# Linear attention in one block of instructions, and the rotation's sum on VectorE

## What was changed

The two blocks of the linear attention become one. The second group of four tiles gets banks of its own, so that no product waits for the gelus of the first group; the query and key gelus get a semaphore ahead of the value gelu; the absolute value of the softplus moves from ScalarE (`Abs`, then `Exp` with scale -1) to VectorE (the smaller of x and -x). In the transformers the sum of the rotation's two parts moves from GpSimd to VectorE, and all tables of steps, of every engine, are set anew; of these the diff shows those of GpSimd and of VectorE in the first transformer.

```diff
 STEPS = {
-    8: ([0, 19, 35, 47, 70, 83, 106, 159, 225, 244, 279, 295, 317, 348, 369, 384],
-        [288, 312, 361, 433, 568, 600, 615, 648]),
-    5: ([0, 17, 42, 62, 100, 227, 256, 294, 310, 338],
-        [164, 214, 251, 417, 456, 490]),
+    8: ([0, 18, 35, 54, 74, 92, 110, 166, 245, 268, 305, 321, 342, 377, 396, 414],
+        [287, 304, 366, 440, 614, 626, 660, 691]),
+    5: ([0, 23, 54, 81, 132, 306, 334, 386, 410, 438],
+        [190, 267, 290, 520, 580, 601]),
 }
 
...
-            def rotated_sum(g):
-                pool_wait("rotated", at(g))
-                nc.gpsimd.tensor_tensor(f.rot_c[:, g % 2], f.rot_c[:, g % 2], f.rot_s[:, g % 2],
-                                        ALU.add).then_inc(sem["rot_summed"], 1)
-
             def scale_qk(g):
                 pool_wait("rnorm_ready", at(g))
...
                 8: [
-                    (items, 185, norms), (items, 193, scale_qk), (groups, 0, low), (groups, 15, add_bias),
-                    (items, 181, clamp), (items, 229, scale_probs_1), (items, 178, rotated_sum),
-                    (groups, 13, rstd), (items, 233, scale_probs_0)],
+                    (items, 183, scale_qk), (groups, 15, rstd), (items, 221, scale_probs_1), (groups, 0, low),
+                    (groups, 30, add_bias), (items, 223, scale_probs_0), (items, 172, norms),
+                    (items, 168, clamp)],
                 5: [
-                    (groups, 63, add_bias), (items, 69, clamp), (items, 139, scale_probs_0), (items, 75, norms),
-                    (groups, 36, rstd), (items, 63, rotated_sum), (items, 79, scale_qk),
-                    (items, 131, scale_probs_1), (groups, 23, low)],
+                    (items, 39, clamp), (groups, 89, add_bias), (items, 127, scale_probs_0), (groups, 19, rstd),
+                    (groups, 0, low), (items, 40, norms), (items, 54, scale_qk), (items, 112, scale_probs_1)],
...
+
+            def rotated_sum(g):
+                dve_wait("rotated", at(g))
+                nc.vector.tensor_tensor(f.rot_c[:, g % 2], f.rot_c[:, g % 2], f.rot_s[:, g % 2],
+                                        ALU.add).then_inc(sem["rot_summed"], 1)
 
             def kT(g):
...
-                    (items, 144, hT), (groups, 15, normalise), (items, 206, mask_and_max_0), (groups, 21, hnT),
-                    (items, 210, invert_sums_1), (items, 159, rotate), (items, 221, invert_sums_0),
-                    (groups, 79, output), (items, 193, kT), (items, 261, update), (groups, 54, gate),
-                    (items, 168, sum_squares), (groups, 0, stats), (items, 203, mask_and_max_1)],
+                    (items, 166, rotate), (groups, 36, hnT), (groups, 16, stats), (groups, 81, gate),
+                    (items, 220, invert_sums_1), (items, 263, update), (groups, 27, normalise),
+                    (items, 174, rotated_sum), (items, 226, invert_sums_0), (items, 212, mask_and_max_0),
+                    (items, 173, sum_squares), (items, 199, kT), (items, 143, hT), (items, 206, mask_and_max_1),
+                    (groups, 92, output)],
                 5: [
-                    (groups, 20, hnT), (groups, 42, gate), (items, 0, hT), (groups, 1, stats), (items, 61, kT),
...
+    def banks(i):
+
+        return ((mem.bank12[:, 0:512], mem.bank12[:, 512:1024], mem.bank3[:, :], mem.bank45[:, 0:512]),
+                (mem.bank67[:, 0:512], mem.bank67[:, 512:1024], mem.bank0[:, :], mem.bank45[:, 512:1024]))[i]
+
+    def linear_banks(i):
+        return (mem.bank12, mem.bank67)[i]
 
     with nc.Block() as block:
 
@@ -844,85 +853,21 @@
...
+                nc.vector.tensor_tensor(a.g_in[:, i], banks(i)[3].rearrange("p (n c) -> p n c", c=P),
                                         a.bias_row[:, 0].unsqueeze(1).to_broadcast([P, GROUP, P]),
                                         ALU.add).then_inc(sem["a_g_in_ready"], 1)
 
-            run_steps(NG, 1, [(0, xT), (-1, normalise), (1, g_in)], ahead=1)
-
...
-            run_steps(NG, 1, [(1, gelus)])
-
...
-            pe.wait_ge(*a_loaded)
-            run_steps(NG, 1, [(0, transposes), (1, products)])
-
-    with nc.Block() as block:
-
-        @block.vector
-        def _(dve):
             def linear(i):
                 dve.wait_ge(sem["a_lin_done"], i + 1)
-                nc.vector.tensor_tensor(a.lin[:, i], (mem.bank12, mem.bank45)[i][:, :].rearrange("p (a n c) -> p a n c", a=2, c=P),
+                nc.vector.tensor_tensor(a.lin[:, i], linear_banks(i)[:, :].rearrange("p (a n c) -> p a n c", a=2, c=P),
                                         a.bias_row[:, 1:3].unsqueeze(2).to_broadcast([P, 2, GROUP, P]),
                                         ALU.add).then_inc(sem["a_lin_ready"], 1)
+
+            def minus_absolute(i):
+                flat = a.lin[:, i].rearrange("p a n c -> p (a n c)")
+                dve.wait_ge(sem["a_lin_ready"], i + 1)
+                nc.vector.scalar_tensor_tensor(out=a.log[:, i].rearrange("p a n c -> p (a n c)"), in0=flat, scalar=-1.0,
+                                               in1=flat, op0=ALU.mult, op1=ALU.min).then_inc(sem["a_abs"], 1)
 
...
             def gated(i):
                 dve.wait_ge(sem["a_o_done"], i + 1)
+                dve.wait_ge(sem["a_g_ready"], i + 1)
...
                 dve.wait_ge(sem["a_y_done"], n + 1)
+                dve.wait_ge(sem["a_bias_added"], 1)
...
+            normalise(0)
+            normalise(1)
+            for i in range(NG):
+                xT(i)
+            for i in range(NG):
+                g_in(i)
             for i in range(NG):
                 linear(i)
+                minus_absolute(i)
             for i in range(NG):
                 softplus(i)
 
             dve.wait_ge(sem["a_heads_done"], NG)
-            nc.vector.tensor_tensor(a.heads[:, :], mem.bank67[:, 0:P], a.blocks[:, :], ALU.mult) \
+            nc.vector.tensor_tensor(a.heads[:, :], mem.bank3[:, 0:P], a.blocks[:, :], ALU.mult) \
...
+            def hidden(i):
+                act.wait_ge(sem["a_up_done"], i + 1)
+                for q in range(2):
+                    last = nc.scalar.activation(a.hq[:, q, i, :], banks(i)[q], ACT.Gelu, bias=a.bias_ch[:, q:q + 1])
+                last.then_inc(sem["a_hidden_ready"], 1)
+
+            def values(i):
+                nc.scalar.activation(a.vT[:, i, :], banks(i)[2], ACT.Gelu, bias=a.bias_ch[:, 2:3]).then_inc(sem["a_v_ready"], 1)
+                act.wait_ge(sem["a_g_in_ready"], i + 1)
+                nc.scalar.activation(a.g[:, i], a.g_in[:, i], ACT.Gelu).then_inc(sem["a_g_ready"], 1)
+
             for i in range(NG):
-                act.wait_ge(sem["a_lin_ready"], i + 1)
-                nc.scalar.activation(a.log[:, i], a.lin[:, i], ACT.Abs).then_inc(sem["a_abs"], 1)
+                hidden(i)
+            for i in range(NG):
+                values(i)
+            for i in range(NG):
                 act.wait_ge(sem["a_abs"], i + 1)
-                nc.scalar.activation(a.log[:, i], a.log[:, i], ACT.Exp, scale=-1.0) \
-                    .then_inc(sem["a_exp"], 1)
+                nc.scalar.activation(a.log[:, i], a.log[:, i], ACT.Exp).then_inc(sem["a_exp"], 1)
             for i in range(NG):
                 act.wait_ge(sem["a_exp"], i + 1)
                 nc.scalar.activation(a.log[:, i], a.log[:, i], ACT.Ln, bias=1.0) \
...
+            def linears(i):
+                pe.wait_ge(sem["a_hidden_ready"], i + 1)
                 for q in range(2):
                     for n in range(GROUP):
-                        last = nc.tensor.matmul((mem.bank12, mem.bank45)[i][:, q * 512 + n * P:q * 512 + (n + 1) * P],
+                        last = nc.tensor.matmul(linear_banks(i)[:, q * 512 + n * P:q * 512 + (n + 1) * P],
                                                 a.hq[:, q, i, n * P:(n + 1) * P], a.w[:, 4 + q, :],
                                                 start=True, stop=True)
                 last.then_inc(sem["a_lin_done"], 1)
+
+            pe.wait_ge(*a_loaded)
+            transposes(0)
+            transposes(1)
+            products(0)
+            products(1)
+            linears(0)
+            linears(1)
+            pe.wait_ge(sem["a_v_ready"], NG)
             for i in range(NG):
                 pe.wait_ge(sem["a_qk_ready"], i + 1)
                 for n in range(GROUP):
-                    last = nc.tensor.matmul(mem.bank67[:, 0:P], a.qk[:, i, 0, n, :], a.qk[:, i, 1, n, :],
+                    last = nc.tensor.matmul(mem.bank3[:, 0:P], a.qk[:, i, 0, n, :], a.qk[:, i, 1, n, :],
                                             start=(i == 0 and n == 0), stop=(i == NG - 1 and n == GROUP - 1))
                 last.then_inc(sem["a_heads_done"], 1)
```

More of the change, by code:

```diff
@@ L452, in _ @@
                 8: [
-                    (items, 144, hT), (groups, 15, normalise), (items, 206, mask_and_max_0), (groups, 21, hnT),
-                    (items, 210, invert_sums_1), (items, 159, rotate), (items, 221, invert_sums_0),
```

(129 more changed lines are left out.)

44 lines of the change are left out of this document (1 added, 43 removed).

## The computation

```python
# linear attention (softplus and gelu exact; HD = 8, SCALE = HD ** -0.5)
q = _heads(softplus(gelu(x @ q_w1.T + q_b1) @ q_w2.T + q_b2))
k = _heads(softplus(gelu(x @ k_w1.T + k_b1) @ k_w2.T + k_b2))
v = _heads(gelu(x @ v_w.T + v_b))
g = _heads(gelu(x @ g_w.T + g_b))
z = jnp.einsum('bhcn,bhc->bhn', q, k.sum(axis=-1)) * SCALE
z = 1.0 / (z + dim)
A = jnp.einsum('bhcn,bhcm->bhnm', q, k)
out = jnp.einsum('bhnm,bhdm->bhdn', A, v) * SCALE
out = (out + v) * z[:, :, None, :]
out = out.reshape(bsz, ntok, dim) * g.reshape(bsz, ntok, dim)
return out @ p_w.T + p_b
...
# one transformer layer, up to the attention
h = shift_token(x)
q, k, v = jnp.split(h @ wqkv, 3, axis=-1)        # to heads
q = l2norm(q) * qs
k = l2norm(k) * ksc
q = q * cos * scale + rotate_half(q) * sin * scale
k = k * cos / scale + rotate_half(k) * sin / scale
o = local_attention(q, k, v)
x = x + o @ wo                                   # then layernorm, gated MLP, residual
```

## The kernel as it stood

| what | before |
|---|---|
| time, median of 3 | 655.24 us |
| profiled execution: time, span of the slowest core | 649.87 us, 648.1 us |
| spans of the 8 cores | 635.5 to 648.1 us |
| busy over the span: PE, DVE, ACT, POOL | 73%, 62%, 46%, 56% |
| granted TensorE clock, mean, core 1 | 0.845 |
| linear attention | 0 to about 62 us |
| first transformer | about 62 to 292 us |
| recurrence | about 292 to 480 us |
| second transformer | about 480 to 644 us |

### Profiler output for the unedited kernel

The page is one execution under the profiler, slowest core; times in us unless marked ns, Lnnn a source line. Parts: engine busy times, 40 slices in busy tenths (PEclk is TensorE's granted clock), DMA queues, the critical chain, the costliest instruction groups (busy, mean ns, idle before and its releaser), DMA issues. The chain is left out here.

```text
span 648.1 us, 15949 instructions; the slowest of 8 cores (635.5 to 648.1 us)
## 1 busy us (share of the span) xinstructions
PE 476.2 (73%) x6394; PEld 346.4 (53%) x6394; DVE 403.5 (62%) x1043; ACT 295.3 (46%) x861; POOL 363.1 (56%) x407
## 2 busy tenths in 40 slices
PE   2456367999988988993997088888724769876795
PEld 1255134677855666782455066676511447753674
DVE  3023568777578887745543787974364676477754
ACT  0250017777445875820135444654201268427761
POOL 1700488995368999614233586510244977299931
PEclk9856567888899999996699558999757689988999
DMA  8910001110001010100000000000000011000110
GB/s 233 250 47 1 0 1 33 34 34 18 9 1 33 18 33 18 27 2 1 0 0 1 1 6 5 4 6 5 3 1 0 0 34 34 9 2 16 35 25 22
DMA packets 11114, 16.22 MB, mean 25 GB/s; under 512 B 2336, under 2 KB 6304, under 8 KB 10912
## 3 DMA queue, kind: packets, MB, share of 16 engines
q1 hardware_dynamic: 11040, 15.20, 9.0%
HBM read 8.57 MB, written 0.33 MB: 14 GB/s over the span
## 5 line engine op out<-in xcount | busy, mean ns | idle before, releaser
L626 PE MATMUL bank<-wqkv,hT 128*128 128x512 f32 x104 | 69.2, 802 | 21.7 <-DVE hT L318 15.6
L529 ACT ACTIVATE probs<-logits,neg_max 128x128 f32<-128x128 f32 x208 | 80.9, 394 | 6.4 <-DVE neg_max L332 6.2
L261 POOL TENSOR_TENSOR rot_c<-rot_c,rot_s 128x1024 f32<-128x1024 f32 x26 | 61.3, 2358 | 34.8 <-DVE rot_s L375 34.7
L256 POOL TENSOR_TENSOR rnorm<-ss,minus_half 128x16 f32<-128x16 f32 x26 | 76.3, 2934 | 1.3
L500 ACT ACTIVATE sq<-bank 128x1024 f32<-128x1024 f32 x26 | 26.5, 1021 | 95.2 <-PE bank L626 95.2
L238 POOL TENSOR_TENSOR probs<-probs,sums 128x512 f32<-128x512 f32 x52 | 53.8, 1041 | 14.8 <-DVE sums L344 14.8
L267 POOL TENSOR_TENSOR rot_c<-rot_c,rnorm 128x1024 f32<-128x1024 f32 x26 | 49.5, 1902 | 1.3
L626 PEld LDWEIGHTS bank<-wqkv,hT 128*128 128x128 f32 x104 | 23.2, 244 | 48.6 <-issue 29.0
L373 DVE TENSOR_TENSOR rot_c<-bank,rope 128x1024 f32<-128x1024 f32 x26 | 31.8, 1222 | 24.1 <-ACT sq L500 22.7
L717 PE MATMUL bank<-kT,qT 64*64 64x128 f32 x832 | 31.8, 295 | 15.2 <-ACT qT L514 10.4
L733 PE MATMUL bank<-hnT,w 128*128 128x256 f32 (+1 forms) x168 | 39.8, 376 | 2.6 <-DVE rot_s L375 2.5
(11 more groups left out here) (294 smaller groups left out, 1227.3 us busy)
## 6 DMA issues: line engine op xcount, KB each, us to landing
v<-v SPq DMA_DIRECT2D x48, 128.0 KB, 2.3
wqkv<-in_wqkv_dram SPq DMA_DIRECT2D x1, 1536.0 KB, 13.7
rope_raw<-in_rope_dram SPq DMA_DIRECT2D x1, 1024.0 KB, 8.6
w<-in_w_dram SPq DMA_DIRECT2D x1, 682.0 KB, 15.6
a_x<-in_x_own_dram SPq DMA_DIRECT2D x2, 256.0 KB, 4.4
x_res<-in_x_ring_dram SPq DMA_DIRECT2D x1, 512.0 KB, 11.5
wo<-in_wo_dram SPq DMA_DIRECT2D x1, 512.0 KB, 16.7
a_weights<-in_a_w_dram SPq DMA_DIRECT2D x1, 448.0 KB, 4.9
```

What stands on the lines that cost most here:

```text
L256: nc.gpsimd.tensor_tensor(f.rnorm[:, g % 4, :], f.ss[:, g % 4, :], mem.minus_half[:, 0:16], ALU.pow).then_inc(sem["rnorm_ready"], 1)
L261: nc.gpsimd.tensor_tensor(f.rot_c[:, g % 2], f.rot_c[:, g % 2], f.rot_s[:, g % 2], ALU.add).then_inc(sem["rot_summed"], 1)
L529: last = nc.scalar.activation(f.probs[:, g % 4, h, :], f.logits[:, g % 2, h, :], ACT.Exp, bias=f.neg_max[:, g % 4, h:h + 1], accum_out=f.s ...
L626: last = nc.tensor.matmul(mem.bank12[:, a * 512:(a + 1) * 512], f.hT[:, c0:c0 + P], mem.wqkv[:, s.layer(g), a * 512:(a + 1) * 512], start= ...
```

## Expected

One chain bounds the linear attention; TensorE is nearly full in the transformers except while streams fill, when GpSimd has each item's long part. 655.2 - 11 (linear attention) - 8 (transformers) = 636 us, range 627 to 646 us.

## On the chip

The kernel now needs 3.1% less time.

The changed kernel took 635.51 us (median) beside 655.2 us for the kernel before: 0.969 of its time, 95% interval 0.966 to 0.972. Timed again later, beside some of the experiments, the same changed kernel took 636.24 us, but the kernel before only 644.59 us: 0.986, interval 0.983 to 0.990. The two measurements of the changed kernel agree; the two of the kernel before do not. Medians are over all executions, while ratios and intervals leave out those in which the cores of a die ran longer at a lower clock.

What follows compares the result with a forecast made beforehand.

Steps and rivals of the forecast that it cites:

- The four products 2 us earlier by banks of their own, the linear products at 23 us instead of 32, and faster: Linear attention: second group's products start about 2 us earlier, linear products near 23 us instead of 32.09; faster counted with 2 us.
- The absolute value on VectorE at 1.2 us a group: Linear attention: costs VectorE about 1.2 us a group, about the same as ScalarE, but puts both groups' operations in one queue.
- The 11 us forecast for this stage: Linear attention: logarithms start near 33 us instead of 43.91, and all behind them moves with them, 11 us.
- GpSimd's shorter part of an item gives 3 to 4 us in the first transformer: While a stream fills, each item's GpSimd stay is 2.4 us shorter; three or four items give 3 to 4 us per stream.
- half of the gain: Filling transformer streams: VectorE's longer queue and the next waits take back half of the 2.4 us an item.
- The same in the second transformer, 3 to 4 us, and 1 us at the ends of layers: Second transformer: shorter GpSimd stays while its stream fills give 3 to 4 us; layer ends in the short stream may add 1.
- GpSimd's root no longer queues behind the sum: Transformers: with the sum on VectorE, the root no longer queues behind it on GpSimd; no separate size given.
- The rival, VectorE holding up copies and banks, 667 us: Transformers: VectorE delays copies and bank releases 1.2 us in each of 26 items, 31 us, giving 667 us; slower overall 0.04.

## Looking back

### Why the prediction was right

The number was right: 636 us predicted, 635.5 measured. The steps that led to it were not all right, and that the number came out is luck. The steps promised 19 us. With the kernel before timed again beside it, the change is worth 8 to 9 us (644.6 to 636.2 us), and the kernel before stood 11 us higher in the first comparison than in that one.

The main cause of the gain is the end of the first block of the linear attention, which is gone. With that block's end alone put back, banks and everything else of the change kept, the kernel took 643.4 us and the stage 62.5 us instead of 53.7. There TensorE stood still for 7.2 us on one core and did its next 32 products in 6.5 us at a granted clock of 0.56, where the changed kernel did them in 3.7 us at 1.00. The block's end waited for a queue that the prediction does not name: on all eight cores TensorE went on 0.40 to 0.45 us after SyncE had issued its last transfer, when GpSimd had been done for 0.9 to 2.5 us. This is read from the order of times and was not tested by itself. The linear attention's change alone took 639.7 us beside 644.8, the transformers' change alone 641.0 beside 644.6.

- The four products 2 us earlier by banks of their own, the linear products at 23 us instead of 32, and faster. Right: they began at 21.3 us and took 3.74 us instead of 6.84. The 2 us of the banks counted only because the block's end was gone.
- The absolute value on VectorE at 1.2 us a group. This step failed. The first of the two took 6.43 us in the profiled core and 3.6 to 5.9 us in the seven others, and in each of the eight it ended 1.1 us after GpSimd's multiplications of tables. The operation reads both inputs from SBUF, and so do GpSimd's. With the block's end put back, so that it ran after those multiplications, it took 1.2 us on every core. With the absolute value alone back on ScalarE the logarithms began at 31.9 us instead of 35.8 on the same core, the stage took 51.0 us, and the kernel 631.5 us. The 11 us forecast for this stage are the 62.1 - 51.0 of that kernel; the change as made got 7 to 8. The Trainium skill, "SBUF — State Buffer", section "Who interferes with whom", says that a VectorE instruction with two SBUF inputs contends with a GpSimd instruction that reads SBUF, and that one with at most one SBUF input, outside the two-port modes, does not. By that rule the trace agrees: the addition with one input in a bank took 1.22 us at the same place. That the two SBUF inputs are the reason rests on this comparison and the page; the same operation with one input in a bank was not run.
- GpSimd's shorter part of an item gives 3 to 4 us in the first transformer. This step failed: 225.9 and 226.0 us. On core 2, which in both traces had a mean clock of 0.97 or more in each stretch of about 60 us once the stream was full, the first layer's last residual sum came 116.3 us after the stage's start instead of 125.1 and the second layer's 206.3 instead of 209.4, but the stage ended after 226.2 instead of 225.9. So the stream did run ahead, and gave it back. TensorE's waits there, before and after (total us, times, longest):

```profile
PE bank L717 <- ACT qT L514: 6.0, 4, 3.6
...
PE bank L672 <- POOL rot_c L267: 5.1, 8, 1.3
...
PE bank L626 <- DVE rot_s L375: 2.7, 3, 1.0
...
PE bank L636 <- DVE hidden L437: 1.4, 1, 1.4
```

```profile
PE bank L627 <- DVE rot_s L369: 12.6, 10, 3.4
...
PE bank L637 <- DVE hidden L436: 4.0, 3, 1.4
PE bank L673 <- POOL rot_c L262: 1.5, 3, 0.9
...
PE bank L718 <- ACT qT L515: 1.3, 1, 1.3
```

The waits for GpSimd's scaling and ScalarE's copy shrink by 8.3 us together, and the wait for the rotation to free the bank grows from 2.7 to 12.6 us. VectorE has 19 us more to do in the stage. The wait for VectorE's product in the gated MLP (`hidden`) grows from 1.4 to 4.0 us, and behind the last residual sum from 1.4 to 2.6 us. TensorE's clock has a part as well: the same 1788 instructions kept it busy 182.9 us at a mean clock of 0.92, before 180.9 us at 0.94. The prediction left half of the gain after VectorE's longer queue and the next waits; nothing was left. How much each of these took was not isolated.
- The same in the second transformer, 3 to 4 us, and 1 us at the ends of layers. Right in size: 164.1 to 160.4 us. In the 50 us in which the stream fills TensorE had done 200 instructions on the profiled core instead of 148, as the step has it; what the ends of layers gave was not measured.
- GpSimd's root no longer queues behind the sum. Half right: the clamp ahead of it now often runs beside VectorE's sum, and takes 0.93 us on average instead of 0.25. With the sum put back on GpSimd alone it takes 0.25 us again.
- The rival, VectorE holding up copies and banks, 667 us. It did not happen in the change as made, and it is real: with the sum on VectorE but the tables of steps of the kernel before, the kernel took 658.6 us, 17 us more than with the sum left on GpSimd. The new tables with the sum on GpSimd took 659.6 us. The new order is a condition of the gain, and the prediction had counted no worth for it.

What filled the gap between 8 or 9 and 20 us is the kernel before, which took 655.2 us in the first comparison and 644.6 us in the second; the changed kernel took 635.5 and 636.2. A part of it can be seen in the profiled execution of before: on cores 0 and 1 the first transformer ran at a lower clock. The same stretch on core 0 and on core 2:

```profile
113.00:170.00 57.00, 53.85 (x559) 41.94 (x557) 38.62 (x80) 38.15 (x120) 44.69 (x35) 0.81 0.11 25
...
113.00:170.00 57.00, 50.16 (x612) 39.59 (x610) 42.97 (x91) 42.05 (x135) 43.01 (x35) 1.00 0.12 27
```

0.81 against 1.00, and 232.8 us for the stage against 225.9; core 1 had the longest span of all, 648.1 us, and core 0 a tie for the next, 644.1, and the time is that of the slowest core. The changed kernel's first trace had no such core. But its second had eight of them and that execution still took 637.1 us, so the lower clock is not a property of either kernel, and 7 us are not 11. The chip does not separate them by itself either: timed again, the kernel before took 644.8 us on one chip and 644.6 us on another. The profiled execution of before itself took 649.9 us and not 655; of those that took 655 there is no trace. What made them slow stays open, and the 11 us are not to be put to the change.

### What to carry to other kernels

The end of a block costs what the slowest queue has left, here by the times SyncE's issues of transfers for later stages, plus an idle TensorE that came back at a clock of 0.56: ask which queue ends last, and what the next stage really needs of it, before giving the groups banks of their own, since with the block's end in place the banks brought nothing. When elementwise work moves to VectorE, look at what GpSimd does at that very moment; an operation of 1.2 us with both inputs in SBUF took up to 6.4 us beside GpSimd's, while an addition of the same size with one input in a bank, or the same work on ScalarE, was not held. Time the kernel before again beside the change: its two medians here, 655 and 645 us, differ by more than the change is worth. Moving an operation between engines also wants a new order of the queues: without it the move of the sum cost 17 us.

### What the runs showed of the hardware

- A VectorE operation with two SBUF inputs, started at 24.59 us, ended at 31.02 us, behind both of GpSimd's multiplications of 4.6 us, which were done at 29.94 us, although the first of them ended at 25.4 us. The second of them went ahead of the operation that was waiting.
- It goes the other way as well: GpSimd's clamp on 16 elements took 0.25 us with the sum on GpSimd and 1.15 us beside VectorE's addition of 1.2 us.
- After an idle time of 7.2 us TensorE's next 32 products took 6.52 us at a granted clock of 0.56. On a core of the kernel before where the idle time was 2.7 us they took 3.8 us at 1.00, as in the changed kernel's first trace, where they followed the four products at once.
- The first transformer took 226 us where TensorE had its full clock in the middle of it and 230 to 233 us where it had 0.81, on no core, two, six or all eight of an execution, in kernels whose difference lies elsewhere. The recurrence behind it, the same code, took 182 us in the execution with all eight low, against 185 us.
